# A mixture-of-experts layer behind a graph layer: router logits on VectorE, b added by accumulating DMAs, slot masks on ScalarE

### What does this kernel compute?

```python
H_ = jnp.einsum('nd,hde->hne', layernorm(x), W)          # 8 heads of 32
x = x + (jnp.einsum('nm,hme->hne', adj, H_) + b)          # heads side by side, 256 columns
xf = layernorm(x)
scores = softmax(xf @ Wg + bg)                            # 8 experts
sc, idx = top_1(scores)
for e in range(8):
    h = relu(xf @ W1[e] + b1[e]) @ W2[e] + b2[e]          # hidden width 1024
    out = where(idx == e, h, out)
x = x + out * sc
```

### Which lines change?

- Router: for chunks 0 to 10 VectorE forms each logit as a product of the normalized row with a column of Wg, summed over 256 numbers: 16 instructions of 128x256 a chunk. For that Wg is transposed once, stored to DRAM and spread to all partitions. Only chunks 11 and 12 still go through transposes and matmuls on TensorE, later than before.
- b is added to x by 13 DMAs that accumulate into x_sb, at most two in flight, issued by GpSimd ahead of its work for the chunks.
- W gets one scale from the largest column norm, a number for each partition, where each column had its own; undoing it is folded into the sums.
- The check of adj lies on ScalarE alone, in four parts; so does the normalization of the chunk.
- The score of a row is stored with the row in DRAM and comes with the gather; the slot table carries two values, not five.
- The masks that place rows in slots are made on ScalarE, as relu(1 - (lane - slot)^2).
- The order of the pieces is changed on every engine, and five small matmuls stand behind the first expert tile's hidden layer.

```diff
-FLAGS_AT = 10
-TRANSPOSE_AT = 12
-ROUTER_AT = 18
-ACT_PARTS = 2
-ACT_PART = 2688
-WARM_START, WARM_PROJECT = 9, 9
-VALUES = 5
-MASK_PARTS = 2
+FLAGS_AT = 8
+LAST_FLAGS_AT = 14
+REDO_AT = 22
+FX_AT = 18
+CHECK_PARTS = 4
+CHECK_PART = CHUNK_WORDS // CHECK_PARTS
...
+            sp.wait_ge(s_gateTs, 1)
+            sp.dma_start(gate_rows.rearrange("k e p -> e k p"), gateT[:, :, :]).then_inc(s_gatew, 16)
+            sp.wait_ge(s_gatew, 16)
+            sp.wait_ge(s_Ts, CHUNKS)
+            sp.wait_ge(s_H, CHUNKS)
+            halves = (gate_low, gate_high)
+            for h in range(2):
+                for k in range(DK):
+                    sp.dma_start(halves[h][:, :, k * P:(k + 1) * P],
+                                 gate_rows[k:k + 1, h * E // 2:(h + 1) * E // 2, :].to_broadcast([P, E // 2, P])).then_inc(s_gate[h], 16)
...
-            def add_b(t):
+            pool.memset(score_out[:, :, 1], 0.0).then_inc(s_score, 1)
+            for t in range(CHUNKS):
                 pool.wait_ge(s_xn, t + 1)
-                for k in range(t * CT, (t + 1) * CT):
-                    pool.tensor_tensor(x_sb[:, k, :], x_sb[:, k, :], b_bc[:, :], ALU.add).then_inc(s_xb, 1)
-            pool.wait_ge(s_small, SMALL)
-            B_AHEAD = 5
-            for t in range(B_AHEAD):
-                add_b(t)
+                if t >= 2:
+                    pool.wait_ge(s_xb[t % 2], 16 * (t // 2))
+                pool.dma_start(x_sb[:, t * CT:(t + 1) * CT, :], b_gnn.unsqueeze(1).to_broadcast([P, CT, D]),
+                               accum_op=ALU.add).then_inc(s_xb[t % 2], 16)
...
+                    pool.wait_ge(s_scored[0], 16)
                     pool.wait_ge(s_table, 1)
                     for i in range(FFN_RING):
                         stage_row_in(i, i)
                     gather(0, 0)
+                pool.wait_ge(s_var2, c + 1)
+                pool.tensor_tensor(rows[:, c % 2, :, D], mv2[:, :, 1], minus_half[:, 0:CT], ALU.pow).then_inc(s_rstd2, 1)
                 pool.wait_ge(s_row, c + 1)
-                pool.dma_start(x2_rows[c * CT * P:(c + 1) * CT * P, :].rearrange("(t p) r -> p t r", p=P),
-                               rows[:, c % 2, :, :]).then_inc(s_stored, 16)
+                pool.dma_start(x2_rows[c * CT * P:(c + 1) * CT * P, 0:D + 2].rearrange("(t p) r -> p t r", p=P),
+                               rows[:, c % 2, :, 0:D + 2]).then_inc(s_stored, 16)
...
-            def check(c):
+            def check(c, part):
                 act.wait_ge(s_adj[c % ADJ_BUFS], 16 * (c // ADJ_BUFS + 1))
-                for part in range(ACT_PARTS):
-                    n = ACT_PARTS * c + part
-                    if n >= 1:
-                        act.wait_ge(s_chka, n)
-                    nc.scalar.activation(junk, adj_bits[c % ADJ_BUFS][:, part * ACT_PART:(part + 1) * ACT_PART, 0], ACT.Copy,
-                                         accum_out=low_any[:, c % 2, part:part + 1]).then_inc(s_chka, 1)
+                n = CHECK_PARTS * c + part
+                if n >= 1:
+                    act.wait_ge(s_chk, n)
+                nc.scalar.activation(junk, adj_bits[c % ADJ_BUFS][:, part * CHECK_PART:(part + 1) * CHECK_PART, 0], ACT.Copy,
+                                     accum_out=low_any[:, c % 2, part:part + 1]).then_inc(s_chk, 1)
...
+            def normalize_x2(c):
+                slot = c % 2
+                act.wait_ge(s_row, c + 1)
+                if c >= 2:
+                    act.wait_ge(s_dot, CT * E * (c - 1))
+                for j in range(CT):
+                    last = nc.scalar.activation(xn[:, slot, j, :], rows[:, slot, j, 0:D], ACT.Identity,
+                                                scale=rows[:, slot, j, D:D + 1], bias=rows[:, slot, j, D + 1:D + 2])
+                last.then_inc(s_xn2, 1)
...
-            check(0)
-            for c in range(1, CHUNKS):
-                check(c)
-                low_sum(c - 1)
-                copy_xnT(c - 1, (c - 1) % 2, s_T2, s_T2s)
-                if c == RANK_AT:
+            def slot_masks(b, turn, tiles, part):
+                k0, k1 = part * tiles // MASK_PARTS, (part + 1) * tiles // MASK_PARTS
+                act.wait_ge(s_pos, turn)
+                for k in range(k0, k1):
+                    nc.scalar.activation(b["slot_mask"][:, k, :], iota_slot_b[:, :], ACT.Square,
+                                         bias=neg_lane[:, k:k + 1]).then_inc(s_square, 1)
+                act.wait_ge(s_square, (0 if turn == 1 else EARLY_K) + k1)
+                nc.scalar.activation(b["slot_mask"][:, k0:k1, :], b["slot_mask"][:, k0:k1, :], ACT.Relu, bias=ones[:, 0:1],
+                                     scale=-1.0).then_inc(s_slotmask, 1)
...
+            for c in range(CHUNKS - 1):
+                low_sum(c)
+                if c + 2 < CHUNKS:
+                    check(c + 2, 0)
+                    check(c + 2, 1)
+                normalize_x2(c)
+                if c == RANK_AT - 1:
                     exps(1, early["soft"][:, 0:EARLY_K * E])
+                if c == CHUNKS - 3:
+                    for part in range(MASK_PARTS):
+                        slot_masks(early, 1, EARLY_K, part)
+                if c + 2 < CHUNKS:
+                    check(c + 2, 2)
+                    check(c + 2, 3)
...
+            for k in range(DK):
+                last = nc.tensor.transpose(p_gate[:, k, :], wg_sb[:, k, :], ident[:, :])
+            last.then_inc(s_gateT, 1)
...
+            def turn_last(n):
+                c = CHUNKS - 2 + n
+                pe.wait_ge(s_xn2, c + 1)
+                if n == 0:
+                    pe.wait_ge(s_table, 1)
+                else:
+                    pe.wait_ge(s_T2s, 1)
                 for j in range(CT):
                     for k in range(DK):
-                        last = nc.tensor.matmul(into[:, j, :], xnT[:, c % 2, j, k, :], wg_sb[:, k, :],
+                        last = nc.tensor.transpose(p_T[0][:, j, k, :], xn[:, c % 2, j, k * P:(k + 1) * P], ident[:, :])
+                last.then_inc(s_T2, 1)
...
+                elif c == TABLE_AT:
+                    aggregate(c, 0, 4, 0)
+                    pe.wait_ge(s_ranked, 1)
+                    pe.wait_ge(s_masks, VALUES)
+                    pe.wait_ge(s_slotmask, MASK_PARTS)
+                    slot_table(early, p_table_early, EARLY_K)
+                    aggregate(c, 4, LAST_FLAGS_AT, 0)
+                    flags(c)
+                    aggregate(c, LAST_FLAGS_AT, TILES, 0)
...
+                aggregate(c, 0, FX_AT, 1)
                 if c == RANK_AT:
-                    aggregate(c, 0, 4, 1)
-                    pe.wait_ge(s_lowtop, c + 1)
                     ranks(1, p_ranks_early, EARLY_K)
-                    aggregate(c, 4, TRANSPOSE_AT, 1)
+                if c == CHUNKS - 1:
+                    transpose_fx(0)
+                    turn_last(0)
+                aggregate(c, FX_AT, REDO_AT, 1)
+                again = learn_redo(c)
+                if c == CHUNKS - 1:
+                    aggregate(c, REDO_AT, TILES - 1, 1)
+                    router_last(0)
+                    aggregate(c, TILES - 1, TILES, 1)
                 else:
-                    aggregate(c, 0, TRANSPOSE_AT + late_by, 1)
-                if c >= 1:
-                    transpose_xn(c - 1, (c - 1) % 2, s_xn2, s_T2)
-                aggregate(c, TRANSPOSE_AT + late_by, ROUTER_AT + late_by, 1)
-                if c >= 1:
-                    router(c - 1, p_log[(c - 1) % 2])
-                again = learn_redo(c)
-                aggregate(c, ROUTER_AT + late_by, TILES, 1)
+                    aggregate(c, REDO_AT, TILES, 1)
                 return again
...
-            transpose_fx(0)
             settle(again, CHUNKS - 1)
             pe.wait_ge(s_free, CHUNKS + 1)
             hidden(0, weights_at(0))
             transpose_fx(1)
+            keep_warm(WARM_FFN, p_y)
...
-                step(nc.vector.tensor_scalar(lo_sum[:, 0, :], p_S[:, 0:D], 2.0, None, ALU.mult))
+                step(nc.vector.tensor_reduce(norm_top[:, :], p_S[:, 0:D], AX.X, ALU.max))
+                step(nc.vector.tensor_scalar(norm_top[:, :], norm_top[:, :], 2.0, None, ALU.mult))
                 step(nc.vector.tensor_scalar(bits, bits, 24, None, ALU.logical_shift_right))
-                step(nc.vector.tensor_scalar(scale.bitcast(I32), bits, -float(1 << 23), float(SCALE_EXP << 23), ALU.mult, ALU.add))
-                step(nc.vector.tensor_scalar(inv_bits, bits, float(1 << 23), float(INV_EXP << 23), ALU.mult, ALU.add))
-                nc.vector.tensor_tensor(w_sb[:, :, :], w_sb[:, :, :], scale.unsqueeze(1).to_broadcast([P, DK, D]),
-                                        ALU.mult).then_inc(s_wscaled, 1)
+                step(nc.vector.tensor_scalar(scale[:, :].bitcast(I32), bits, -float(1 << 23), float(SCALE_EXP << 23), ALU.mult, ALU.add))
+                step(nc.vector.tensor_scalar(inv_scale[:, :].bitcast(I32), bits, float(1 << 23), float(INV_EXP << 23), ALU.mult, ALU.add))
```

(171 more changed lines are left out.)

195 lines of the change are left out of this document (100 added, 95 removed).

### What does the profiler show before the change?

How to read it: one execution, slowest core, us unless ns; L and a number is a source line. 1 busy time by engine, 2 the same in 40 slices (tenths; PEclk the granted TensorE clock), 3 DMA queues, 4 the chain that set the end, 5 groups by cost and what they waited for, 6 DMA issues and landing times.

```text
span 492.2 us, 8012 instructions
## 1 busy us (share of the span) xinstructions
PE 465.8 (95%) x2196; PEld 293.0 (60%) x2197; DVE 238.9 (49%) x667; ACT 169.9 (35%) x309; POOL 154.4 (31%) x299
## 2 busy tenths in 40 slices
PE   5998999989999999979999999999999999999990
PEld 5875444444444545444766666767676767676670
DVE  5883344454445776834688444343434343333330
ACT  1577544443444454412222222222223222222220
POOL 5487322222222110141224342333324242423230
PEclk9999999999999999988999999999999999999996
DMA  8990367767898776489601010101000010101000
GB/s 252 439 428 27 133 267 271 274 258 301 339 443 350 299 266 232 172 296 431 248 22 44 23 44 23 33 16 30 18 29 28 25 32 21 36 21 33 17 13 6
DMA packets 7892, 76.82 MB, mean 156 GB/s; under 512 B 2072, under 2 KB 2110, under 8 KB 4784
## 3 DMA queue, kind: packets, MB, share of 16 engines
q1 hardware_dynamic: 3600, 65.80, 33.1%
q0 software_dynamic: 4256, 10.52, 7.4%
HBM read 70.37 MB, written 7.52 MB: 158 GB/s over the span
## 4 chain that ended last, share of the span: by engine, by line
PE 78%; DVE 9%; DMA 5%; issue 3%; POOL 1%; DVEq 1%; ACT 0%; SPq 0%; POOLq 0%
PE p_agg L661 26%; PE p_agg L778 21%; PE p_y L800 20%; PE p_agg L790 5%; DMA x_sb<-x 3%; DMA x_sb<-x_rows,row_in 2%; PE p_y L694 2%; PE p_T L628 2%; PE p_T L761 1%; DVE xn L888 1%; DVE stats L863 1%; PE p_agg L637 1%; DVE xn L991 1%; DVE mv L870 0%; DVE stats L975 0%
## 5 line engine op out<-in xcount | busy, mean ns | idle before, releaser
L661 PE MATMUL p_agg<-arena 128*128 128x512 f16 x676 | 154.6, 379 | 0.7 <-ACT reuse L519 0.7
L778 PE MATMUL p_agg<-arena,x_sb 128*128 x256 | 118.2, 605 | 1.6 <-ACT x_sb L579 1.1
L800 PE MATMUL p_y<-arena,reuse 128*128 x496 | 117.5, 380 | 0.8 <-DVE reuse L1169 0.6
L800 PEld LDWEIGHTS p_y<-arena,reuse 128*128 128x128 f32 x496 | 91.5, 190 | 24.9 <-issue 15.3
L661 PEld LDWEIGHTS p_agg<-arena 128*128 128x128 bf16 x676 | 64.1, 99 | 69.6 <-ACT reuse L519 1.1
L427 POOL DMA_INDIRECT x_sb<-x_rows,row_in x33 | 34.4, 1043 | 152.8 <-DVE reuse L1195 151.5
L778 PEld LDWEIGHTS p_agg<-arena,x_sb 128*128 128x128 f32 x256 | 47.2, 195 | 49.5 <-issue 49.5
L537 ACT ACTIVATE arena<-arena 128x2688 bf16<-128x2688 uint16 x26 | 63.4, 2439 | 0.5
L1177 DVE COPY reuse<-p_agg 128x512 f32<-128x512 f32 x32 | 22.1, 690 | 62.3 <-PE p_agg L778 62.2
L1190 DVE TENSOR_TENSOR reuse<-p_y,x_sb 128x256 f32<-128x256 f32 x31 | 13.2, 425 | 77.5 <-PE p_y L800 75.2
L566 ACT ACTIVATE reuse<-p_agg,b_now 128x128 f32<-128x128 f32 x124 | 35.4, 368 | 43.0 <-PE p_agg L790 43.0
(11 more groups left out here) (172 smaller groups left out, 400.5 us busy)
## 6 DMA issues: line engine op xcount, KB each, us to landing
arena<-adj SPq DMA_DIRECT2D x13, 3328.0 KB, 11.6
arena<-w_exp SPq DMA_DIRECT2D x8, 2048.0 KB, 10.8
x_rows<-rows POOLq DMA_DIRECT2D x13, 260.0 KB, 5.0
x_sb<-x SPq DMA_DIRECT2D x1, 2304.0 KB, 13.6
x_sb<-x SPq DMA_DIRECT2D x1, 1024.0 KB, 5.2
x_sb<-b SPq DMA_DIRECT2D x1, 1024.0 KB, 13.8
x_sb<-x_rows,row_in POOLq DMA_INDIRECT x33, 2.8
out<-reuse,row_out POOLq DMA_INDIRECT x31, 2.5
```

The lines of the kernel that those rows point to most:

```text
L661: nc.tensor.matmul(p_agg[c % 2][:, j, :], adj_half[c % ADJ_BUFS][:, k, j * P:(j + 1) * P, 1], h_parts[:, k, :, :], start=k == 0, stop=k == ...
L778: last = nc.tensor.matmul(p_h[:, n * 512:(n + 1) * 512], fxT[:, k, :], arena[:, bass.ds(at + (k * HID + n * 512), 512)], start=k == 0, sto ...
L800: last = nc.tensor.matmul(p_y[:, 0:D], hT_sb[:, j, :], arena[:, bass.ds(at + (DK * HID + j * D), D)], start=j == 0, stop=j == HB - 1)
```

### How fast was the old version?

| | |
|---|---|
| median of 3 runs | 494.48 us (493.15 to 494.88) |
| the profiled execution | 494.0 us, its span 492.2 us |
| TensorE (PE) busy | 465.8 us, 95% of the span |
| VectorE (DVE), ScalarE (ACT), GpSimd (POOL) busy | 238.9, 169.9, 154.4 us |
| end of chunk 0, end of chunk 12 | 56.3 us, 218.3 us |
| granted clock of TensorE, mean | 0.985 of full speed |

### What was expected?

The prediction took TensorE to set the pace in aggregation, with VectorE needing 10 to 14 us against 12 a chunk. Its terms, -17 + 8 + 3 - 2 = -8 us, gave 486.5 us, between 473 and 503.

### Faster or slower?

The edit cost 6.5% of the run time.

The changed kernel takes 526.87 us (524.98 to 526.97), the kernel before beside it 494.3 us: 1.0652 times as long, 95% interval 1.0635 to 1.0668. It is slower by 32.6 us, and lies outside the range of the prediction, on the side that was called the less likely one.

A forecast was written before the change was run, and what follows sets the result against it.

The forecast's parts named there:

- the less likely one: Whole kernel: the changed kernel is slower than the kernel before, chance 0.30, against 0.63 for faster by over 0.3%.
- the size of the DMA run: Aggregation start: accumulating DMAs, two at a time on GpSimd's queue, can hold back the first row shifts; 3 us.
- TensorE's part: Aggregation: eleven of thirteen chunks lose router matmuls (0.96 us) and transposes (0.63 us), 1.6 us a chunk, 17 us in all.
- the products on VectorE: Router in aggregation: 16 products with a sum, bounded by 0.40 and 0.65 us each, 6.4 to 10.4 us a chunk.
- The way to a slower kernel: Aggregation: products cost 0.6 us or more, VectorE sets each chunk, decisions of chunks 9 to 12 come late; about 503 us.
- what the end gives back: Aggregation end: VectorE falls behind, slot masks (7 us) start late, the last chunk waits for its slot table some 8 us.
- the expert stage stays: Expert stage: unchanged in itself, apart from a possible gain in its first tile.
- The first tile: Start of the expert stage: first expert tile, 6.52 us before, may gain 1 to 3 us from a denser end.

### Why was the prediction wrong?

The main cause of the measured outcome: the 13 DMAs that add b to x, issued as one run on GpSimd's queue ahead of its work for the chunks, cost 36 us. With b added by GpSimd's tensor instructions again and all else as changed the kernel takes 490.9 us, 0.7% less than before; with these DMAs alone put into the kernel before it takes 532.8 us. The result is slower by 32.6 us because 36 us are lost there and some 3.5 us won by the rest.

- **The step that failed: the size of the DMA run.** The prediction named it in one clause (the DMAs "can hold back the first row shifts too") and gave it 3 us, the only term of its sum that is left for it, with no row behind the size. Measured, it is 36 us. The trace has its issues from 47 to 100 us; VectorE's first row sum waits 39.1 us for the end of the run, and TensorE 30.7 for that sum, with 3.9 more for the check, which ScalarE's order puts behind the first rows. Behind the wait of 30.7 us the granted clock is at half (0.50 in the stretch from 90 to 105 us): eight matmuls take 3.57 us instead of 1.90, and the 44 behind the second wait 11.46 instead of 9.67. Chunk 2 takes 49.8 us instead of 11.7. The size could have been bounded from the kernel before. Its load of b, one row to all partitions on GpSimd's queue and half as large as each of these DMAs, took 11.7 us to land beside the first loads of adj. Its small stores on the same queue, 260 KB each, took 5.0 us, and 13 of those, two at a time, are some 32 us by estimate, which would have held back the first row sum, due at 61 us, until about 80.
- **Why the run takes 53 us.** The 13 DMAs move 256 KB each in pieces of 1 KB (797 packets for 0.77 MB from 90 to 100 us), together 3.4 MB. With nothing beside them they move 73 GB/s (54 to 58 us) and 77 GB/s (90 to 100 us), which is 3.4 to 3.6 us each and 44 to 47 us for all. From 59 to 85 us two loads of adj pass; in the stretch of 60 to 75 us the queue of the DMAs moved 0.70 MB in 723 packets, 47 GB/s, and that of adj 3.73 MB in 156, and the three DMAs issued at 60.6, 64.3 and 74.7 us took 13.6, 18.0 and 11.7 us. So beside a load they had 47 GB/s, against 73 without. Three suspicions about the rate of 73 GB/s fell or shrank. Plain copies in place of the accumulating ones gave 524.6 us and 76 GB/s (54 to 58 us), so the addition is not the price; they went in packets of 4 KB, so packets of 1 KB are not the whole price either. A separate source address for each piece gave 90 GB/s and shortened chunk 2 from 49.8 to 43.9 us, so reading one kilobyte again and again is a part of it, and not the larger one (the kernel's 512.7 us are also 6.4 us shorter by an expert tile, as its other sums choose other experts). All thirteen issued at once moved 81 GB/s where two at a time moved 74 (54 to 60 us), so the limit of two is a small part as well. What makes up the rest, the kind of queue for one, was not tried and stays open.
- **What the loss hangs on is where the run stands.** The same DMAs, two ahead and then one for each chunk, give 494.7 us, no different from the kernel before. Without any wait between them, but still ahead of the rest, they give 524.5 us: then the first store of rows stands behind them in the queue and lands after 44.9 us. So taking out the waits does not help here; the order in the queue does.
- **Right: TensorE's part.** The prediction gave the router's matmuls and transposes 1.6 us a chunk, from their summed durations. A chunk without a hole takes 11.68 us in the changed kernel and 13.08 before, so the gain is 1.4 us: from start to start the two pieces take 0.81 and 0.49 us in the kernel before, as the last of each is still ending when the next piece begins. With b added on GpSimd chunks 1 to 8 gain 13.1 us together; 1.9 of that come from chunk 4, which took 14.94 us before, 1.4 of it a hole that the profile puts down to no other engine.
- **Right in direction, too dear: the products on VectorE.** They were bounded by 0.40 to 0.65 us each, from the duration of another instruction, 484 ns. One starts every 0.35 us, each before the one ahead has ended; 16 are 5.5 us a chunk. VectorE is busy 10.9 of 13.5 us, and in a chunk without a hole TensorE still sets the pace. The way to a slower kernel that the prediction called the strongest, a product of 0.6 us or more, did not happen; the time was on that side for another reason. The records are 422 ns long and 346 ns apart: the duration, as the prediction took it, was above the price of one in a row here.
- **Right: what the end gives back.** The prediction expected VectorE to fall behind where two chunks' products and the choice of experts follow each other, the slot masks on ScalarE to take 7 us behind that, and TensorE to wait 8 us for the slot table. With b on GpSimd TensorE waits 4.3 us in chunk 10 and 3.2 in chunk 12, 7.5 in all, and both waits come from that place. A store of rows of 10.7 us holds back VectorE's products until 149.1 us; then it works through 30 of them and the choice until 164.2, and the row sum of chunk 8 starts 10.6 us behind its matmuls. The wait in chunk 10 is for the check, half of which ScalarE has behind those late rows; the one in chunk 12 is for the slot masks, which a second store, of 10.2 us, puts later still and which take 7.8 us. What the prediction left out is the clock behind each wait: its mean is 0.81 in chunk 10 and 0.91 in chunk 12. Chunk 10 is 5.3 us longer than before, chunk 12 3.3, and chunk 0 3.9, of which 1.9 are a wait for the check, now on ScalarE alone. These 12.5 us given back, of 15.8 won in the other chunks, are why the rest of the change is worth only 3.5 us in the end.
- **Right: the expert stage stays.** It takes 273.8 us behind chunk 12 against 274.0. The first tile gained its 2.9 us (3.63 instead of 6.52), as expected, and a wait of 3.0 us for gathered rows, at 273 us, took them back.

### What carries over to other kernels?

Before work is moved from an engine to DMAs, price them by what is under way at that moment: pieces of 1 KB moved 73 GB/s here with the engines otherwise free, and 47 beside a large load. Then ask what stands behind them in the same issuing queue: small transfers that nobody wants yet should be issued one by one, just ahead of their use, and not as a run ahead of stores that the first chunk waits for (494.7 us against 526.9 here). An engine that is relieved gains nothing when its queue is then held by the thing that relieves it: the additions that these DMAs replaced took GpSimd 18.7 us in all, and no wait for them stands in the trace of the kernel before. And a run of independent instructions is priced from start to start, not by the mean duration: 0.35 us here, where the two records are 0.42 and 0.08.

### What did the runs show that was not expected?

- An accumulating DMA was no slower than a plain copy of the same 256 KB (73 and 76 GB/s from 54 to 58 us; GpSimd waited 38.6 and 41.4 us for the run), with four times the packets, 256 against 64; only its issue costs more, 1.25 against 0.73 us.
- A product with a sum over 256 numbers runs at one per 0.35 us on VectorE, its separate accumulator read included. With b added on GpSimd 7 of the 176 products take 2.1 us instead of 0.42, and each of the seven is the one during which a pair of those additions (1.4 us) ran. Chunks 1 to 8 took 11.68 us all the same.
- Behind a wait of 3.5 us in TensorE's work the clock falls as well: in chunk 10 of the changed kernel 44 matmuls then take 11.27 us where they take 9.67 in the chunk after it; the mean granted clock of the two chunks is 0.90 and 1.00.
